# Third logits chunk behind PE's first transposes, undrained logits reads, ACT making POOL's mean factor

## The chip, the cores and the metric

The kernel runs on one core of one Trainium2 chip. Its engines work side by side and meet only through semaphores: PE (TensorE, matrix products and transposes), DVE (VectorE), ACT (ScalarE), POOL (GpSimd) and SP (SyncE, which here issues the DMAs). The metric is the device time of one execution in microseconds (us), as the median of several runs. All other times come from one execution that the hardware profiler recorded.

## The reference, cut to what matters

```python
h = maximum(layernorm(x), 0)               # x: 4096 x 128
R = adj + eye;  R = R / R.sum(-1)          # adj: 4096 x 4096
Z = 0;  Xf = Xa = h
for n in range(2):                         # two steps
    q = Xa @ W1.T @ W2.T;  k = Xa @ W3.T
    probs = softmax(q @ k.T)               # 4096 x 4096
    # per row: sort descending, keep while the sum of those before is under 0.9
    A = probs * keep;  A = A / A.sum(-1)
    Xf = R @ Xf
    Xa = A @ Xa
    Z = Z + Xf @ U1[n].T + Xa @ U2[n].T
out = x + layernorm(h + Z) * gain + shift
```

The costly part is the top-p mask: each row of 4096 probabilities is cut where the mass above reaches 0.9. The kernel does not sort. It guesses a threshold, measures how far it is off, corrects it, and settles the exact cut among the few values just below the corrected threshold.

## The kernel before

There are two steps (s = 0, 1). In each, the 4096 rows are 32 tiles of 128 rows, worked on as 16 pairs (p or pr is the pair, v = 0 or 1 the tile in it). A tile of unnormalised probabilities is 128 x 4096 in float32 in SBUF, in a ring of six buffers e. Each engine has its program written out by hand, slot by slot; slot p works on several pairs at once:

- PE makes the logits of pair p+1: eight chunks of 1024 columns (four for each tile), each of four float16 matmuls (L892, L893), in two PSUM buffers lg that alternate. Chunks 0 and 1 are made early, in the middle of the slot before; chunks 2 to 7 at the head of the slot. PE also transposes the masked pair p-1 (sixteen units of four transposes, L933, into the two buffers aux), multiplies the transposed pieces with the values (attend, L947), and works through the product with adj (propagate, L911 and L918), one 128 KB piece of adj at a time.
- DVE reads the logits out of PSUM (evacuate, L552), scaled and with the sign turned, with a running minimum over the chunks of a tile. Then it reads the results of attend (L695 to L702) and of propagate (L713 to L719). Then it treats pair p: two window passes for each tile (L567), each followed by eight MAX8 (L570), a search among the candidates found (L578 to L602), and the mask over each whole tile (L726).
- ACT takes the exponential of each tile of pair p+1 with its sum z (L412), and then measures two thresholds with four passes for the first (L421 counts, L429 sums the shortfall, for each tile) and two for the second (L421). Between these passes it copies the transposed units from PSUM to the buffers pt for PE (L447), two at a time.
- POOL turns a handful of numbers per row into the thresholds, in short instructions of one or two columns, each followed by a drain: first_threshold (L238 to L254) once the minimum and z of a tile are there; second_threshold once ACT has measured the first; after_second and window_top, which end with hi, the top of the window (L331), for which DVE waits ahead of its first window pass of the pair.

So a pair passes DVE (logits), ACT (exponential), POOL (first threshold), ACT (counts), POOL (second threshold), ACT (counts), POOL (hi) and DVE (window, mask), and POOL begins on pair p+1 when hi of pair p is out. The first threshold uses the mean of exp(logit) as it would be were all logits of the row at their mean: L244 and L245 form exp of minus (the tile's minimum plus the row's mean logit), held in mu_row (L521), with a power; L247 multiplies z with it.

The release of a PSUM buffer lg is told by the semaphores logits_read (first three chunks of a tile) and max_ready (the last one); max_ready also starts ACT and POOL on the tile. After each read of a chunk DVE drains, since the next chunk uses the minimum so far (L553). In the last slots of a step no logits are left to be made. In the first slots of the second step DVE and PE also project the features (L524).

A tile whose cut is not found among its candidates is searched again (retry, L648); that adds a window, a search and a mask.

## Time and profile before

| | |
|---|---|
| median of 3 runs | 1915.88 us (1913.55 to 1917.03) |
| the profiled execution | 1912.65 us, span 1910.8 us |
| DVE busy | 1634.7 us, 86% of the span |
| PE busy | 1571.2 us, 82% |
| ACT busy | 1296.0 us, 68% |
| POOL busy | 1276.7 us, 67%, in 2323 instructions |
| mean granted PE clock | 0.94 of full speed |
| chain that ended last | POOLq 34%, DVE 23%, issue 19%, PE 10% |

Shares of busy time are averages over two steps with different search lengths, over their starts and their ends. POOL's instructions are short and each is followed by a drain, so its busy share leaves out the time between them. "Idle before <- X" in a row is how long the engine had nothing to do ahead of that instruction, and what released it; "issue" there means that nothing the profile shows released it.

### The profile page before, as it was taken

Reading aid. Unit: us, or ns where it says so; the run is one execution under the profiler, and the core shown is the slowest. Engines: PE = TensorE matmul, PEld = TensorE weight load, DVE = VectorE, ACT = ScalarE, POOL = GpSimd, SP = SyncE. Lnnn points to the kernel's source line nnn. Section 1 sums busy time; section 2 is a strip of 40 time slices with the busy share of each in tenths; the row PEclk is TensorE's granted clock in tenths of the full one; section 3 lists DMA queues with packets and bytes.
Section 4 is the critical chain, followed back from the end, with each engine's and each line's share of the span. In section 5 each row is a group of like instructions: output and inputs, shape, how many; then the busy total and the mean of one; then the engine's idle time right before and its main releaser. Section 6 shows DMA issues by size and latency. Waiting matters only on the chain.

```text
span 1910.8 us, 37016 instructions
## 1 busy us (share of the span) xinstructions
PE 1571.2 (82%) x11874; PEld 1368.0 (72%) x11874; DVE 1634.7 (86%) x3626; ACT 1296.0 (68%) x1162; POOL 1276.7 (67%) x2323
## 2 busy tenths in 40 slices
PE   6658888889488889889499889888888888988864
PEld 2447777777477777778458778777777777887764
DVE  6489988988898888887657999999999999999977
ACT  5758777777377777776157677777767667777723
POOL 2477777777457777776006777777777777777753
PEclk9879999999799999999799999999999999999987
DMA  2322222222122222222001422222222222322221
GB/s 62 89 86 86 74 78 73 84 79 84 53 75 73 84 79 84 84 84 70 21 1 38 146 84 87 82 72 73 79 78 87 82 81 87 90 83 74 75 71 45
DMA packets 158450, 144.04 MB, mean 75 GB/s; under 512 B 16752, under 2 KB 157168, under 8 KB 158192
## 3 DMA queue, kind: packets, MB, share of 16 engines
q1 hardware_dynamic: 158192, 141.17, 25.1%
q8 instruction: 93, 1.52, 0.3%
q14 instruction: 165, 1.35, 0.2%
HBM read 139.00 MB, written 2.10 MB: 74 GB/s over the span
## 4 chain that ended last, share of the span: by engine, by line
POOLq 34%; DVE 23%; issue 19%; PE 10%; DVEq 6%; ACT 2%; DMA 2%; POOL 2%; ACTq 1%; SPq 0%
POOLq L205 31%; DVE e L552 7%; DVE cand L570 5%; DVE win L567 5%; PE pv L947 3%; PE sacc L911 3%; DVEq L633 2%; DMA s_ring<-in_adj_t 2%; DVE cand L591 1%; DVEq L611 1%; PE aux L933 1%; PE sacc L871 1%; DVE top L582 1%; ACT junk L429 1%; ACTq L423 1%
## 5 line engine op out<-in xcount | busy, mean ns | idle before, releaser
L447 ACT ACTIVATE pt<-aux 128x512 f32<-128x512 f32 x512 | 286.3, 595 | 333.0 <-PE aux L933 309.1
L421 ACT ACTIVATE junk<-e,stats 128x4096 uint8<-128x4096 f32 x128 | 474.7, 3709 | 30.9 <-POOL stats L253 26.5
L933 PE MATMUL aux<-ident,e 128*128 128x128 f32 x2048 | 322.4, 285 | 119.1 <-ACT pt L447 77.7
L412 ACT ACTIVATE e<-e,stats 128x4096 f32<-128x4096 f32 x64 | 237.4, 3710 | 183.0 <-DVE e L552 182.6
L570 DVE MAX8 cand<-win 128x8 f32<-128x256 f32 x1040 | 352.8, 411 | 9.5
L933 PEld LDWEIGHTS aux<-ident,e 128*128 128x128 f32 x2048 | 249.1, 147 | 137.0 <-ACT pt L447 76.3
L567 DVE SCALAR_TENSOR_TENSOR win<-e,stats 128x2048 f32<-128x2048 f32 x128 | 301.5, 2355 | 47.9 <-POOL stats L331 37.0
L947 PE MATMUL pv<-xaE,pt 128*128 128x129 f32 x2048 | 285.6, 285 | 55.8 <-DVE hE L702 55.8
L947 PE MATMUL pv<-hE,pt 128*128 128x129 f32 x2048 | 285.3, 284 | 51.1 <-DVE xaE L698 51.1
L911 PE MATMUL sacc<-hE,s_ring 128*128 128x129 f32 x2048 | 290.1, 281 | 39.6 <-DVE xf L714 33.4
L947 PEld LDWEIGHTS pv<-xaE,pt 128*128 128x128 f32 x2048 | 263.3, 200 | 64.5 <-DVE hE L702 62.5
L552 DVE TENSOR_SCALAR_CACHE_REDUCE e<-lg,mx 128x1024 f32<-128x1024 f32 x192 | 246.4, 1283 | 71.3 <-PE lg L893 47.1
L947 PEld LDWEIGHTS pv<-hE,pt 128*128 128x128 f32 x2048 | 263.3, 200 | 59.9 <-DVE xaE L698 57.9
L911 PEld LDWEIGHTS sacc<-hE,s_ring 128*128 128x128 f32 x2048 | 263.7, 196 | 48.8 <-DVE xf L714 33.8
L911 PE MATMUL sacc<-xf,s_ring 128*128 128x128 f32 x2048 | 288.3, 279 | 9.8 <-DMA s_ring<-in_adj_t 6.5
L726 DVE SCALAR_TENSOR_TENSOR e<-e,sm 128x4096 f32<-128x4096 f32 x65 | 291.5, 4484 | 3.1 <-issue 0.5
L911 PEld LDWEIGHTS sacc<-xf,s_ring 128*128 128x128 f32 x2048 | 260.6, 194 | 20.0 <-DMA s_ring<-in_adj_t 11.5
L429 ACT ACTIVATE junk<-e,stats 128x4096 uint8<-128x4096 f32 x64 | 237.4, 3710 | 0.7
L892 PE MATMUL lg<-k_hi,q 128*128 128x512 f16 x512 | 198.0, 387 | 29.3 <-DVE e L552 26.5
L893 PE MATMUL lg<-k_lo,q 128*128 128x512 f16 x512 | 196.6, 384 | 0.0
L892 PEld LDWEIGHTS lg<-k_hi,q 128*128 128x128 f16 x512 | 50.3, 98 | 115.9 <-DVE e L552 80.1
L244 POOL TENSOR_SCALAR stats<-stats,mu_row 128x1 f32<-128x1 f32 x64 | 22.6, 353 | 155.0 <-DVE e L552 143.5
(176 smaller groups left out, 2100.4 us busy)
## 6 DMA issues: line engine op xcount, KB each, us to landing
s_ring<-in_adj_t SPq DMA_DIRECT2D x1024, 128.0 KB, 2.1
e<-in_x SPq DMA_DIRECT2D x4, 512.0 KB, 6.0
out<-e SPq DMA_DIRECT2D x8, 256.0 KB, 2.3
win<-in_u_t SPq DMA_DIRECT2D x4, 64.0 KB, 1.9
ident<-in_ident SPq DMA_DIRECT2D x1, 64.0 KB, 5.8
w<-in_w_tt SPq DMA_DIRECT2D x1, 64.0 KB, 3.5
k_hi<-in_gain SPq DMA_DIRECT2D x1, 64.0 KB, 9.2
k_hi<-in_shift SPq DMA_DIRECT2D x1, 64.0 KB, 5.3
```

The lines of the kernel that those rows point to most:

```text
L205: pool.drain()
L421: a_(junk[:], ring(s, t)[:], ACT.Sign, bias=m[f"t{n}"][:, v:v + 1], scale=-1.0, accum_out=m[f"g{n}"][:, v:v + 1]).then_inc((g0_ready, g1_r ...
L429: a_(junk[:], ring(s, t)[:], ACT.Relu, bias=m["t0"][:, v:v + 1], scale=-1.0, accum_out=m["f"][:, v:v + 1]).then_inc(f_ready, 1)
L447: a_(pt[idx % NPT][:], aux[i % 2][:], ACT.Copy).then_inc(tiles_copied, 1)
L552: v_.tensor_scalar(buf[:, CH * c:CH * (c + 1)], lg[i % 2][:], -LS, mx[:, NCH * v + c - 1:NCH * v + c] if c > 0 else None, ALU.mult, ALU.mi ...
L567: op(v_.scalar_tensor_tensor(win[:], buf[:, cols], hi[:, v:v + 1], buf[:, cols], ALU.is_lt, ALU.mult, accum_out=lh[:, NWC * v + c:NWC * v ...
L570: v_.max(c3[:, v, WC // SEG * c + sg, :], win[:, SEG * sg:SEG * (sg + 1)])
L726: return v_.scalar_tensor_tensor(buf[:], buf[:], TS[:, v:v + 1], buf[:], ALU.is_ge, ALU.mult)
L892: mm(o, q, k_hi[:, cols], start=True, stop=False)
L911: last = mm(sacc[:, DE * m:DE * m + w], s_ring[n % AB][:, 256 * j + P * m:256 * j + P * (m + 1)], src_f[s][:, t * fw[s]:t * fw[s] + w], st ...
L933: last = tr(aux[q % 2][:, P * m:P * (m + 1)], buf[:, P * t:P * (t + 1)], ident[:])
L947: last = mm(pv[:, DE * v:DE * v + D + 1], buf[:, P * j:P * (j + 1)], row_tile(srcE[s], t, D + 1), start=t == 0, stop=t == T - 1)
```

## The change

Four edits:

- PE's order at the head of a slot. The third chunk of logits (number 2) came behind four units of transposes and six pieces of propagation; it now comes behind two units and one piece. Units 2 and 3 follow between the next chunks, then one piece of propagation behind each of the chunks 4 to 7, and the last three pieces behind all logits.
- DVE's reads of the logits. All eight chunks of a pair use one form, without the running minimum of the chunks before, and no drain between them. The minimum of a tile is made by a reduction over its four chunk minima (lowest): for tile 0 behind the fifth chunk, for tile 1 inside attended, behind the reciprocal there (in the first two slots behind the eighth chunk). So max_ready moves, and logits_read is now raised by every chunk.
- POOL's mean factor. mu_row has its sign turned; ACT forms the factor "over" with an Exp over one column ahead of each tile's large Exp; POOL's two instructions for it go, and the multiplication with z takes over the limit.
- The search. The target mass d is subtracted once from the mass above the window; the comparison that followed for each tile is now one instruction for both tiles, and a product and a sum are split over two rounds.

PE at the head of a slot of the first step, in the kernel before (aux: transposes, sacc: propagation, lg: logits; two chunks shown):

```order
L933 MATMUL aux<-ident,e 128x128 x8
L911 MATMUL sacc<-hE,s_ring 128x129 x6
L933 MATMUL aux<-ident,e 128x128 x4
L911 MATMUL sacc<-hE,s_ring 128x129 x4
L933 MATMUL aux<-ident,e 128x128 x4
L911 MATMUL sacc<-hE,s_ring 128x129 x2
L892 MATMUL lg<-k_hi,q 128x512
L893 MATMUL lg<-k_lo,q 128x512
L892 MATMUL lg<-k_hi,q 128x512
L893 MATMUL lg<-k_lo,q 128x512
L911 MATMUL sacc<-hE,s_ring 128x129 x2
```

The same place in the changed kernel, whose line numbers on PE are nine higher:

```order
L942 MATMUL aux<-ident,e 128x128 x8
L920 MATMUL sacc<-hE,s_ring 128x129 x2
L901 MATMUL lg<-k_hi,q 128x512
L902 MATMUL lg<-k_lo,q 128x512
L901 MATMUL lg<-k_hi,q 128x512
L902 MATMUL lg<-k_lo,q 128x512
L942 MATMUL aux<-ident,e 128x128 x4
L901 MATMUL lg<-k_hi,q 128x512
L902 MATMUL lg<-k_lo,q 128x512
L901 MATMUL lg<-k_hi,q 128x512
L902 MATMUL lg<-k_lo,q 128x512
L942 MATMUL aux<-ident,e 128x128 x4
```

Two units of transposes and five pieces of propagation (two matmuls each) that stood ahead of the third chunk now stand behind it.

DVE from the first logits chunk of a slot to its first window pass, in the kernel before (mx: chunk minima, stats: the tile's numbers):

```order
L552 TENSOR_SCALAR e0,mx<-lg0 128x1024
L552 TENSOR_SCALAR e0,mx<-lg1,mx 128x1024
L552 TENSOR_SCALAR e0,mx<-lg0,mx 128x1024
L552 TENSOR_SCALAR e0,stats0<-lg1,mx 128x1024
L552 TENSOR_SCALAR e1,mx<-lg0 128x1024
L552 TENSOR_SCALAR e1,mx<-lg1,mx 128x1024
L552 TENSOR_SCALAR e1,mx<-lg0,mx 128x1024
L552 TENSOR_SCALAR e1,stats0<-lg1,mx 128x1024
L695 RECIPROCAL sm<-pv 128x2
L698 TENSOR_TENSOR xaE<-pv,sm 128x2x128
L713 RECIPROCAL rinv<-sacc 128x2
L714 TENSOR_TENSOR xf<-sacc,rinv 128x256
```

In the changed kernel, a slot of the first step (up to the read of attend):

```order
L545 TENSOR_SCALAR e4,mx<-lg0 128x1024
L545 TENSOR_SCALAR e4,mx<-lg1 128x1024
L545 TENSOR_SCALAR e4,mx<-lg0 128x1024
L545 TENSOR_SCALAR e4,mx<-lg1 128x1024
L545 TENSOR_SCALAR e5,mx<-lg0 128x1024
L553 TENSOR_REDUCE stats2<-mx 128x1
L545 TENSOR_SCALAR e5,mx<-lg1 128x1024
L545 TENSOR_SCALAR e5,mx<-lg0 128x1024
L545 TENSOR_SCALAR e5,mx<-lg1 128x1024
L700 RECIPROCAL sm<-pv 128x2
L553 TENSOR_REDUCE stats2<-mx 128x1
L705 TENSOR_TENSOR xaE<-pv,sm 128x2x128
```

The minimum of the first tile, which ACT waits for, moves from the fourth chunk to a reduction behind the fifth, and that of the second tile to a reduction behind the reciprocal.

```diff
@@ POOL, first_threshold
-                pool.wait_ge(max_ready, s * T + t + 1)
-                op(ts(a, m["negm"], mu_row[:, t:t + 1], MU_MIN, ALU.add, ALU.max))
-                op(tt(a, INV_E, a, ALU.pow))
                 pool.wait_ge(z_ready, s * T + t + 1)
-                op(ts(a, z, a, None, ALU.mult))
+                op(ts(a, z, m["over"], MOST, ALU.mult, ALU.min))
@@ ACT, exp
                 act.wait_ge(max_ready, s * T + t + 1)
+                a_(m["over"][:, v:v + 1], m["negm"][:, v:v + 1], ACT.Exp, bias=mu_row[:, t:t + 1], scale=-1.0)
                 a_(buf[:], buf[:], ACT.Exp, bias=m["negm"][:, v:v + 1], scale=-1.0,
                    accum_out=m["z"][:, v:v + 1]).then_inc(z_ready, 1)
@@ DVE, evacuate
-                    v_.tensor_scalar(buf[:, CH * c:CH * (c + 1)], lg[i % 2][:], -LS,
-                                     mx[:, NCH * v + c - 1:NCH * v + c] if c > 0 else None, ALU.mult, ALU.min,
-                                     accum_out=low).then_inc(max_ready if last else logits_read, 1)
-                    dve.drain()
+                v_.tensor_scalar(ring(s, 2 * pr + v)[:, CH * c:CH * (c + 1)], lg[n % 2][:], -LS, None, ALU.mult, ALU.min,
+                                 accum_out=mx[:, i:i + 1]).then_inc(logits_read, 1)
+                if i == NCH:
+                    dve.drain()
+                    lowest(pr, 0)
+
+            def lowest(pr, v):
+
+                v_.tensor_reduce(stat[pr % 3]["negm"][:, v:v + 1], mx[:, NCH * v:NCH * (v + 1)], AX.X, ALU.min
+                                 ).then_inc(max_ready, 1)
@@ DVE, window_search
-                        v_.tensor_tensor(A1[:, a:b], LH[:, a:b], d[:, a:b], ALU.is_le)
+                        v_.tensor_tensor(A1[:, a:b], LH[:, a:b], d[:, a:b], ALU.subtract)
                     if r == 1:
-                        v_.scalar_tensor_tensor(V8[:, a:b], A1[:, a:b], 4.0, V8[:, a:b], ALU.mult, ALU.add)
+                        v_.tensor_scalar(A2[:, a:b], A1[:, a:b], 0.0, 4.0, ALU.is_le, ALU.mult)
+                    if r == 2:
+                        v_.tensor_tensor(V8[:, a:b], V8[:, a:b], A2[:, a:b], ALU.add)
...
-                for v in tiles:
-                    c = slice(NTOP * v, NTOP * v + w)
-                    v_.scalar_tensor_tensor(wn[:, c], pre[:, c], d[:, v:v + 1], top[:, c], ALU.is_le, ALU.mult)
+                op(v_.scalar_tensor_tensor(by_two(wn, w)[:, a:b], by_two(pre, w)[:, a:b], 0.0, by_two(top, w)[:, a:b],
+                                           ALU.is_le, ALU.mult))
@@ DVE, attended
                 op(v_.reciprocal(inv, z3[:, :, D]))
+                if pr + 3 < PAIRS:
+                    lowest(pr + 3, 1)
@@ PE, slot
                     transposed(0, 1)
-                    propagated(3)
-                    transposed(2)
-                    propagated(2)
-                    transposed(3)
                     propagated(1)
                     logits(s, p + 1, 2)
-                    propagated(1)
+                    transposed(2)
                     logits(s, p + 1, 3)
-                    logits(s, p + 1, 4)
-                    propagated(1)
-                    logits(s, p + 1, 5)
-                    logits(s, p + 1, 6)
-                    logits(s, p + 1, 7)
+                    transposed(3)
+                    for n in range(4, 2 * NCH):
+                        logits(s, p + 1, n)
+                        propagated(1)
+                    propagated(TAIL_RX - 5)
```

## Rows read from the trace of the kernel before

**Rows 1.** Waits: engine and line, what for, total us, times, longest.
```profile
DVE win L567 <- POOL stats L331: 37.0, 3, 23.2
```
**Rows 2.** DVE in time, first step: start us, us, instruction, [idle before, releaser].
```profile
149.32 2.35 DVE L567 SCALAR_TENSOR_TENSOR win<-e,stats 128x2048 f32<-128x2048 f32 x1
...
408.87 2.35 DVE L567 SCALAR_TENSOR_TENSOR win<-e,stats 128x2048 f32<-128x2048 f32 x1
...
436.36 4.49 DVE L726 SCALAR_TENSOR_TENSOR e<-e,sm 128x4096 f32<-128x4096 f32 x1
...
445.64 1.23 DVE L552 TENSOR_SCALAR_CACHE_REDUCE e<-lg 128x1024 f32<-128x1024 f32 x1
...
450.58 1.28 DVE L552 TENSOR_SCALAR_CACHE_REDUCE e<-lg,mx 128x1024 f32<-128x1024 f32 x1 [2.23 <-PE lg L893]
...
460.79 2.35 DVE L567 SCALAR_TENSOR_TENSOR win<-e,stats 128x2048 f32<-128x2048 f32 x1
```
**Rows 3.** POOL in time, from one hi to the next in the first step.
```profile
405.68 0.73 POOL L331 TENSOR_SCALAR stats<-stats 128x1 f32<-128x1 f32 x2 [0.18 <-issue]
406.60 0.29 POOL L244 TENSOR_SCALAR stats<-stats,mu_row 128x1 f32<-128x1 f32 x1 [0.18 <-issue]
...
407.79 0.30 POOL L247 TENSOR_SCALAR stats<-stats 128x1 f32<-128x1 f32 x1 [0.17 <-issue]
...
408.97 2.34 POOL L249 TENSOR_SCALAR stats<-stats 128x1 f32<-128x1 f32 x1 [0.16 <-issue]
...
413.36 0.27 POOL L253 TENSOR_SCALAR stats<-stats 128x1 f32<-128x1 f32 x1 [0.16 <-issue]
...
436.46 4.43 POOL L294 TENSOR_TENSOR stats<-stats 128x2 f32<-128x2 f32 x1
...
457.88 0.74 POOL L331 TENSOR_SCALAR stats<-stats 128x1 f32<-128x1 f32 x2 [0.18 <-issue]
```
**Rows 4.** ACT in time: first count of the same pair, and its last sum.
```profile
413.66 3.71 ACT L421 ACTIVATE junk<-e,stats 128x4096 uint8<-128x4096 f32 x1
...
431.99 0.20 ACT L429 ACTIVATION_READ_ACCUMULATOR junk<-e,stats 128x1 f32 x1
```
**Rows 5.** DVE in time, first window passes of pair 0 in both steps.
```profile
94.48 2.35 DVE L567 SCALAR_TENSOR_TENSOR win<-e,stats 128x2048 f32<-128x2048 f32 x1 [23.15 <-POOL stats L331]
...
1040.88 2.35 DVE L567 SCALAR_TENSOR_TENSOR win<-e,stats 128x2048 f32<-128x2048 f32 x1
...
1046.11 2.38 DVE L567 SCALAR_TENSOR_TENSOR win<-e,stats 128x2048 f32<-128x2048 f32 x1
```
**Rows 6.** POOL in time beside these window passes.
```profile
94.64 2.36 POOL L244 TENSOR_SCALAR stats<-stats,mu_row 128x1 f32<-128x1 f32 x1 [0.19 <-issue]
...
1046.09 0.31 POOL L252 TENSOR_SCALAR stats<-stats 128x1 f32<-128x1 f32 x1 [0.17 <-issue]
1046.56 2.06 POOL L253 TENSOR_SCALAR stats<-stats 128x1 f32<-128x1 f32 x1 [0.16 <-issue]
```
**Rows 7.** DVE in time, second step: first and last of 14 windows, one slot's chunks.
```profile
1094.02 2.35 DVE L567 SCALAR_TENSOR_TENSOR win<-e,stats 128x2048 f32<-128x2048 f32 x1
...
1345.85 1.23 DVE L552 TENSOR_SCALAR_CACHE_REDUCE e<-lg 128x1024 f32<-128x1024 f32 x1
...
1356.04 1.28 DVE L552 TENSOR_SCALAR_CACHE_REDUCE e<-lg,mx 128x1024 f32<-128x1024 f32 x1 [0.18 <-issue]
...
1359.07 2.35 DVE L567 SCALAR_TENSOR_TENSOR win<-e,stats 128x2048 f32<-128x2048 f32 x1
...
1782.87 2.35 DVE L567 SCALAR_TENSOR_TENSOR win<-e,stats 128x2048 f32<-128x2048 f32 x1
```
**Rows 8.** PE in time, a unit of transposes late in the slot.
```profile
428.06 0.66 PE L933 MATMUL aux<-ident,e 128*128 128x128 f32 x4 [1.13 <-ACT pt L447]
```
**Rows 9.** The page's groups of instructions: busy us, mean ns of one, idle before.
```profile
L570 DVE MAX8 cand<-win 128x8 f32<-128x256 f32 x1040 | 352.8, 411 | 9.5
```
**Rows 10.** DVE in time, a reduction of two columns of four.
```profile
429.75 0.16 DVE L578 TENSOR_REDUCE sm<-lh 128x2 f32<-128x4 f32 x1
```

More of the change, by code:

```diff
@@ L92, in top_p_graph_mix @@
         cst = sb("cst", [P, 16])
-        STATS = ("negm", "z", "f", "g0", "g1", "hi", "d", "t0", "t1", "sig", "slope", "bend", "l0", "rd", "mid", "gap",
+        STATS = ("negm", "over", "z", "f", "g0", "g1", "hi", "d", "t0", "t1", "sig", "slope", "bend", "l0", "rd", "mid", "gap",
                  "sq", "rise", "rt", "rest", "step", "a", "b", "c")
@@ L208, in _ @@
             tt, ts = g_.tensor_tensor, g_.tensor_scalar
-            for c, val in enumerate((-0.5, 2.718281828459045, math.exp(-Z10 * ZROOT), LNR, 0.5, -1.0, math.exp(-1.0))):
+            for c, val in enumerate((-0.5, 2.718281828459045, math.exp(-Z10 * ZROOT), LNR, 0.5, -1.0)):
                 g_.memset(cst[:, c:c + 1], val)
             pool.drain()
-            NEGH, EULER, KROOT, SMALL, HALF, NEG1, INV_E = (cst[:, c:c + 1] for c in range(7))
+            NEGH, EULER, KROOT, SMALL, HALF, NEG1 = (cst[:, c:c + 1] for c in range(6))
             def rstd(n):
@@ L537, in projected, with evacuate @@
                 last.then_inc(proj_read, 1)
-            def evacuate(s, pr, v, chunks=range(NCH)):
-                t = 2 * pr + v
-                gt = s * T + t
-                buf = ring(s, t)
-                negm = stat[pr % 3]["negm"][:, v:v + 1]
-                for c in chunks:
-                    i = gt * NCH + c
-                    if gt >= RING:
-                        dve.wait_ge(tiles_transposed, 8 * (gt - RING) + 2 * (c + 1))
-                    dve.wait_ge(logits_ready, i + 1)
-                    last = c == NCH - 1
-                    low = negm if last else mx[:, NCH * v + c:NCH * v + c + 1]
-                    v_.tensor_scalar(buf[:, CH * c:CH * (c + 1)], lg[i % 2][:], -LS,
-                                     mx[:, NCH * v + c - 1:NCH * v + c] if c > 0 else None, ALU.mult, ALU.min,
-                                     accum_out=low).then_inc(max_ready if last else logits_read, 1)
+            def evacuate(s, pr, i):
+                v, c = divmod(i, NCH)
+                gt = s * T + 2 * pr + v
+                n = gt * NCH + c
+                if gt >= RING:
+                    dve.wait_ge(tiles_transposed, 8 * (gt - RING) + 2 * (c + 1))
+                dve.wait_ge(logits_ready, n + 1)
+                v_.tensor_scalar(ring(s, 2 * pr + v)[:, CH * c:CH * (c + 1)], lg[n % 2][:], -LS, None, ALU.mult, ALU.min,
+                                 accum_out=mx[:, i:i + 1]).then_inc(logits_read, 1)
+                if i == NCH:
                     dve.drain()
+                    lowest(pr, 0)
+            def lowest(pr, v):
+                v_.tensor_reduce(stat[pr % 3]["negm"][:, v:v + 1], mx[:, NCH * v:NCH * (v + 1)], AX.X, ALU.min
+                                 ).then_inc(max_ready, 1)
             c3 = cand[:].rearrange("p (v s m) -> p v s m", v=2, m=8)
@@ L571, in window, with by_two @@
                     dve.drain()
+            def by_two(buf, w):
+                return buf[:].rearrange("p (v c) -> p v c", v=2)[:, :, 0:w]
             def window_search(s, k, tiles):
@@ L673, in retry @@
                 window_search(s, pr % 3, (v,))
+                dve.drain()
                 op(ts(B1, DONE, -1.0, 1.0, ALU.mult, ALU.add))
@@ L731, in slot @@
                 if p + 1 < PAIRS and (s, p) != (1, 0):
-                    evacuate(s, p + 1, 0)
-                    evacuate(s, p + 1, 1)
+                    for i in range(2 * NCH):
+                        evacuate(s, p + 1, i)
+                    if p < 2:
+                        dve.drain()
+                        lowest(p + 1, 1)
                 if (s, p) == (1, -1):
                     for c in range(CHUNKS):
-                        evacuate(s, 1, c // NCH, [c % NCH])
+                        evacuate(s, 1, c)
+                        if c == CHUNKS - 1:
+                            dve.drain()
+                            lowest(1, 1)
                         projected(c)
@@ L874, in chunk_read @@
             def chunk_read(idx):
-                tile, c = divmod(idx, NCH)
-                if c == NCH - 1:
-                    pe.wait_ge(max_ready, tile + 1)
-                else:
-                    pe.wait_ge(logits_read, (NCH - 1) * tile + c + 1)
+                pe.wait_ge(logits_read, idx + 1)
             def logits(s, pr, i):
```

10 lines of the change are left out of this document (5 added, 5 removed).

## The prediction, made before the changed kernel was run

> **What bounds the kernel now.** I read the list of waits first, then one slot of each step engine by engine in order of time. All times are microseconds of the profiled execution, by the start column.
>
> In the first step DVE looks like the bound. In [rows 2] it opens pair p's first window at 408.87, masks from 436.36, starts to read the next logits at 445.64 and opens the next window at 460.79. Only one idle time above a quarter of a microsecond lies in between: 2.23 for the third logits chunk. Window to window is 51.92 here, and (460.79 - 149.32) / 6 = 51.91 over six slots.
>
> POOL and ACT have a loop of their own that is just as long. [Rows 3, 4] give one turn: POOL ends the top of the window (hi, L331) at 405.68 + 0.73 = 406.41; it makes the first threshold by 413.36 + 0.27 = 413.63 (7.22 after hi); ACT starts to count at 413.66, runs four passes with copies between them and has the last sum at 431.99 + 0.20 = 432.19 (18.53); POOL has the next hi at 457.88 + 0.74 = 458.62 (26.43). Together 0.03 + 7.22 + 18.53 + 26.43 = 52.21. DVE hardly waits for it, only three times in the program [rows 1], because in [rows 2, 3] hi comes 2.2 to 2.5 before the window. So whatever DVE gains beyond some 2 a slot meets this loop.
>
> **The change part by part.**
>
> *POOL's mean factor.* Two instructions go, from 406.60 to 407.79 in [rows 3]: 1.19 off the loop, were nothing else to move. ACT gets a one-column Exp ahead of each large one. No row shows that form; it lies between the accumulator read of 0.20 [rows 4] and, as a cautious end, the 0.66 of four PE transposes [rows 8], and below nothing it cannot be, as it is added work. I take 0.3. In an ordinary slot it costs nothing: ACT then waits for the threshold anyway. At the start of each step it lies on the path, twice.
>
> *Third chunk.* PE's order puts five groups of propagation and two of transposes behind it. But PE itself is paced by ACT's copies: in [rows 8] it waits 1.13 for one at 428.06, and DVE reads the third chunk 22.5 later. Should the threshold come later against the window, as I find below, the same transpose, 14.4 behind the first counting pass as today, comes some 22 after the window, and the third chunk at 22 + 22.5 less seven groups at up to 0.66, which is 40 to 42 after it. DVE would want it at 36.77 + 2.6 = 39.4. So of the 2.23 DVE may get back anything from nothing to nearly all.
>
> *No drain, one form of read.* The spacing is 1.46. Instructions of DVE without a drain between them overlap: MAX8 takes 411 ns alone, but 1040 of them kept DVE busy for 352.8, which is 0.34 each [rows 9], so 0.07 is regained at a joint. A chunk then needs about 1.23 plus what PE makes it wait; I take 1.25. The ends are 1.15 (all of the joint and the read hidden) and 1.46 (nothing gained). Seven gaps give 7 x 0.21 = 1.5; the two reductions give back 0.16 each [rows 10], and the drain ahead of the first about as much as one of them. Net 1.1 a slot.
>
> A sentence of the Trainium skill speaks against this item: VectorE: DVE Perf Modes, section "The DRAIN you can't avoid", holds that the pipe is flushed between DVE instructions whether or not one puts semaphores there, so that leaving a drain out saves nothing. By it the spacing stays 1.46; the MAX8 row disagrees, and the case stands below as a rival.
>
> *The search.* One 32-column instruction less, one two-column one more: between +0.1 and -0.3, I take -0.1.
>
> *The lowest value of each tile, and so the exponential.* The first tile's exponential waits for the fifth chunk, not the fourth: 1.25 + 0.3 later. Hidden in ordinary slots; at the start of each step it is exposed, 1.2 net of closer spacing. With the two small Exps the first window of a step comes 1.8 later; in the second step half of that is hidden under projections.
>
> **What the faster DVE meets.** In the first step DVE could go to 36.7 + 12.1 = 48.8, or 51 with the third chunk late. The loop would be 52.2 - 1.2 = 51.0 if its stalls stayed. They don't: once DVE waits for hi, its window pass starts 0.03 after hi (at 94.48 in [rows 5]) and POOL's first instruction 0.16 behind it, inside the pass (at 94.64 in [rows 6], 2.36 in place of 0.29). Behind that POOL needs about 3.3 for the six others (5.84 from 407.79 to 413.63, less 2.07 of stall and 0.45 for the first) and, the second pass being 5.2 behind the first, is caught by that too. The trace has exactly that sequence once, where the window opened late at 1040.88 and the two removed instructions lay ahead of it: the last one is caught at 1046.56 for 2.06 and the threshold comes at 1048.62, 7.74 after the window [rows 5, 6]. So the threshold is at hi + 7.77, not hi + 7.22 - 1.19 = hi + 6.0: the second lockout takes back 1.75 and more. The loop is 7.77 + 0.03 + 18.53 + 26.43 = 52.8, or down to 52.0 as POOL, now nearer to the masks, loses less to them; I take 52.3, against 51.91. Eleven such slots: +4. Three slots that DVE paces (the first pair's, the one with a retried tile and the one behind it) gain 1.0 to 3.2 each: -6.5. The step's start: +1.8. First step: about -0.5.
>
> In the second step DVE needs 52.99 - 1.2 = 51.8. With DVE late by 0.2 to 4 against hi only one lockout falls on the threshold, the loop is near 51, and DVE sets the pace. The first slot decides: its loop has no copies between ACT's passes and is short, so that DVE should open its second window about 1 behind hi. Then 14 slots at -1.2 give -17; the start +0.9. Sum: -0.5 + 0.9 - 17 = -17 (rounded), from the profiled execution's 1912.65 (span 1910.8) to 1896. The median of the runs is 1915.88, 3.2 more; on that scale 1899.
>
> **The rivals.**
> - *Second step also bound by POOL.* DVE is ready before hi from its start, each threshold is locked out twice, and the pace is 52.4, not 51.8: 14 x 0.6 = 8 less is gained, 1907. For it: the two paces are only 0.6 apart. Against: the short first slot.
> - *No second lockout.* POOL's seven instructions slip through with one stall, the first step runs at 52.3 - 1.75 = 50.5, and 12 slots gain 21 more: 1878. For it: 5.2 between two window passes is only a few tenths less than POOL needs. Against: the sequence at 1046.56.
> - *Dropped drains give nothing.* DVE's spacing stays 1.46, the second step keeps 52.9, the first is as forecast: 1915, no change. Against it: MAX8.
> - *One POOL instruction more is caught.* In [rows 5, 6] the sixth instruction starts at 1046.09 and the second pass at 1046.11: it slips through by 0.02. If the pass starts first, that instruction is caught and the last one follows: 0.46 more in every slot in which DVE waits for hi, and the loop of 52.8 to 52.9 then binds both steps. First step +0.5 x 12 = +6, second nothing gained: 1921. It decides from 0.02 on.
>
> **How the numbers follow.** Forecast 0.42, with its own range 1892 to 1905; second step POOL-bound 0.20; no second lockout 0.13; drains give nothing 0.10; one more caught 0.10; anything else that costs time (another tile retried since Exp on ACT rounds otherwise than POOL's power) 0.05. A measurement tells about 0.2% (3.8) from no change, so faster means under 1912. Faster: 0.42 + 0.13 and 0.17 of the 0.20 = 0.72. Same: 0.10, 0.03 and 0.01 of the last two = 0.14. Slower: 0.14. The range 1878 to 1916 leaves out half of the case without a second lockout and the two cases above no change.
>
> **What would show it.** In the first step DVE waits about 1 or more for hi at every window, where it waits nowhere today; POOL's first instruction of a pair takes 2.3 and its last one 2; ACT's first count starts 7.7 to 7.8 after hi; window to window is 52.0 to 52.8; the third chunk still makes DVE wait somewhat. In the second step there is no wait for hi but at its two ends, chunks lie 1.25 apart, and window to window is 51.5 to 52. It is wrong if the threshold comes at hi + 6 in the first step, if chunks stay 1.4 apart, or if the number of retried tiles changes.

## The result, and the profile after

| | before | after |
|---|---|---|
| median of 6 runs each, on one chip | 1917.38 us (1913.55 to 1918.97) | 1911.06 us (1908.52 to 1913.87) |
| ratio | | 0.9971, 95% interval 0.9960 to 0.9982 |
| the profiled execution, its span | 1912.65, 1910.8 us | 1911.28, 1909.5 us |
| mean granted PE clock | 0.940 | 0.928 |
| DVE busy, POOL busy | 1634.7, 1276.7 us | 1619.3, 1224.8 us |

The change gained 0.29%, where -0.9% had been forecast as the likeliest. DVE has 15.4 less to do and POOL 51.9, and nearly none of it reached the end. (The profiled execution of before lies 4.7 under the median of its runs here, so the two traces alone differ by 1.3; what follows is about these 1.3.)

The list of waits of the changed kernel says where DVE now stands still: engine and line, what for, us in all, times, longest.

```profile
DVE e L545 <- PE lg L902: 65.3, 55, 3.0
DVE win L566 <- POOL stats L328: 48.5, 16, 27.5
```

The second answers to [rows 1], which had 3 times: DVE now waits for hi in nearly every slot of the first step. The first was 50.3 before. By DVE's rows about 27 of it now lies in the second step's slots, where it was about 4.

**First step: the pace as forecast.** POOL of the changed kernel, in order of time, from the hi that answers to the one at 405.68 in [rows 3] to the next:

```profile
402.69 0.74 POOL L328 TENSOR_SCALAR stats<-stats 128x1 f32<-128x1 f32 x2 [0.18 <-issue]
403.62 2.36 POOL L244 TENSOR_SCALAR stats<-stats 128x1 f32<-128x1 f32 x1 [0.19 <-issue]
...
408.68 2.46 POOL L249 TENSOR_SCALAR stats<-stats 128x1 f32<-128x1 f32 x1 [0.17 <-issue]
411.30 0.27 POOL L250 TENSOR_SCALAR stats<-stats 128x1 f32<-128x1 f32 x1 [0.16 <-issue]
...
455.22 0.74 POOL L328 TENSOR_SCALAR stats<-stats 128x1 f32<-128x1 f32 x2 [0.18 <-issue]
```

DVE in the same slot: its read of the third chunk, and the window that answers to the one at 408.87 in [rows 2]:

```profile
393.27 1.23 DVE L545 TENSOR_SCALAR_CACHE_REDUCE e<-lg 128x1024 f32<-128x1024 f32 x1 [2.95 <-PE lg L902]
...
403.47 2.35 DVE L566 SCALAR_TENSOR_TENSOR win<-e,stats 128x2048 f32<-128x2048 f32 x1 [0.87 <-POOL stats L328]
```

DVE waits 0.87 for hi and opens its window 0.04 behind it; POOL's first instruction falls into that window pass (2.36) and its sixth into the second (2.46). The threshold is at 411.57, 8.14 behind hi. The next hi is 52.53 behind this one.

**Second step: not as forecast.** PE of the changed kernel at the head of a slot, in order of time:

```profile
1390.60 0.61 PE L920 MATMUL sacc<-xf,s_ring 128*128 128x128 f32 x4
1394.65 0.61 PE L901 MATMUL lg<-k_hi,q 128*128 128x512 f16 x1 [3.43 <-DVE e L545]
1395.05 0.63 PE L902 MATMUL lg<-k_lo,q 128*128 128x512 f16 x1
...
1396.33 1.06 PE L942 MATMUL aux<-ident,e 128*128 128x128 f32 x4
1397.18 0.63 PE L901 MATMUL lg<-k_hi,q 128*128 128x512 f16 x1
```

DVE in the same slot, its first five chunks (what answers to [rows 7]):

```profile
1393.35 1.23 DVE L545 TENSOR_SCALAR_CACHE_REDUCE e<-lg 128x1024 f32<-128x1024 f32 x1
...
1394.50 1.22 DVE L545 TENSOR_SCALAR_CACHE_REDUCE e<-lg 128x1024 f32<-128x1024 f32 x1
...
1396.66 1.22 DVE L545 TENSOR_SCALAR_CACHE_REDUCE e<-lg 128x1024 f32<-128x1024 f32 x1 [0.93 <-PE lg L902]
...
1399.22 1.23 DVE L545 TENSOR_SCALAR_CACHE_REDUCE e<-lg 128x1024 f32<-128x1024 f32 x1 [1.33 <-PE lg L902]
...
1401.20 1.22 DVE L545 TENSOR_SCALAR_CACHE_REDUCE e<-lg 128x1024 f32<-128x1024 f32 x1 [0.75 <-PE lg L902]
```

And busy time by stretches (busy us and instructions of PE, weight loads, DVE, ACT, POOL; then the granted clock, the DMA share and GB/s), in the changed kernel:

```profile
1382.00:1391.00 9.00, 9.00 (x83) 9.00 (x81) 8.44 (x11) 5.36 (x6) 8.11 (x7) 1.00 0.46 133
1394.60:1400.30 5.70, 5.65 (x18) 3.21 (x19) 3.44 (x5) 0.91 (x2) 3.70 (x14) 0.50 0.00 0
1400.30:1407.00 6.70, 6.70 (x48) 5.23 (x46) 5.71 (x15) 4.48 (x6) 2.46 (x8) 1.00 0.27 79
```

The same view of the kernel before, in the same slot, from the end of PE's work ahead of the third chunk:

```profile
1398.30:1400.30 2.00, 0.40 (x4) 0.20 (x2) 1.29 (x3) 0.58 (x1) 1.29 (x6) 1.00 0.65 199
1400.30:1408.50 8.20, 7.21 (x36) 3.50 (x36) 7.15 (x11) 3.79 (x2) 5.62 (x19) 1.00 0.12 33
```

PE has nothing to do for 3.43 ahead of the third chunk, since that chunk's buffer is free only when DVE has read the first. Behind it the granted clock is 0.50, the lower of its two levels (1.2 of 2.4 GHz), until 1400.3. A chunk and the four transposes behind it then take PE 1397.18 - 1394.65 = 2.53, and DVE, which needs 1.2, waits 0.93 + 1.33 + 0.75 = 3.0. PE of the kernel before at this place:

```profile
1396.76 1.06 PE L911 MATMUL sacc<-xf,s_ring 128*128 128x128 f32 x8
1397.65 0.60 PE L933 MATMUL aux<-ident,e 128*128 128x128 f32 x4
1398.09 0.61 PE L911 MATMUL sacc<-xf,s_ring 128*128 128x128 f32 x4
1400.33 0.39 PE L892 MATMUL lg<-k_hi,q 128*128 128x512 f16 x1 [1.63 <-DVE e L552]
```

It was idle for 1.63, and the clock stayed at 1.00 while PE made the chunks. It fell later, once they were made (PE, and the stretch behind it):

```profile
1411.51 2.09 PE L947 MATMUL pv<-xaE,pt 128*128 128x129 f32 x8 [2.85 <-DVE hE L702]
1411.40:1414.70 3.30, 3.19 (x15) 3.19 (x16) 3.04 (x6) 3.16 (x3) 2.99 (x3) 0.50 0.00 0
```

So the kernel before has the lower clock too, in eleven of the fourteen slots in which the second step reads the chunks of pairs 2 to 15; but it begins 11.2 to 13.9 behind a slot's first read, when all eight chunks are made, and makes none of them late. In the changed kernel it falls where DVE waits for chunks: in twelve of these slots, from 0.8 ahead of the first read to 2.1 behind it.

In the first two such slots of the changed kernel the clock stayed at 1.00 as well (behind 1.95 and 3.30 of idle time), and they took 51.1 and 52.0 from first chunk to first chunk; the eleven behind them have late chunks and took 52.9 to 53.9. Windows in the second step, the first and the last of 14:

```profile
1088.11 2.35 DVE L566 SCALAR_TENSOR_TENSOR win<-e,stats 128x2048 f32<-128x2048 f32 x1
...
1781.61 2.35 DVE L566 SCALAR_TENSOR_TENSOR win<-e,stats 128x2048 f32<-128x2048 f32 x1
```

(1781.61 - 1088.11) / 13 = 53.35, against 52.99 in [rows 7].

### The profile page after: what moved, and what is told of

It is laid out like the page before. It is cut to its first block, busy times and chain, and to the rows that moved or that the text cites. A ratio compares the mean times of both kernels' runs of the same rounds, so it can differ in the third digit from the quotient of the medians.

```text
span 1909.5 us, 36674 instructions
## 1 busy us (share of the span) xinstructions
PE 1558.8 (82%) x11874; PEld 1380.7 (72%) x11874; DVE 1619.3 (85%) x3695; ACT 1309.0 (69%) x1226; POOL 1224.8 (64%) x2194
## 4 chain that ended last, share of the span: by engine, by line
POOLq 32%; DVE 23%; issue 21%; PE 12%; DVEq 8%; POOL 2%; DMA 1%; SPq 0%; ACT 0%; ACTq 0%
POOLq L205 30%; DVE cand L569 7%; DVE win L566 7%; DVEq L637 3%; PE sacc L920 3%; PE lg L901 2%; PE lg L902 2%; DVE cand L596 2%; DVEq L614 2%; DVE e L545 1%; DVE top L585 1%; PE aux L942 1%; POOLq L280 1%; DVEq L570 1%; DVEq L586 1%
## 5 line engine op out<-in xcount | busy, mean ns | idle before, releaser
L942 PE MATMUL aux<-ident,e 128*128 128x128 f32 x2048 | 329.6, 290 | 179.1 <-ACT pt L445 142.6
L942 PEld LDWEIGHTS aux<-ident,e 128*128 128x128 f32 x2048 | 254.8, 150 | 211.8 <-issue 113.1
L545 DVE TENSOR_SCALAR_CACHE_REDUCE e<-lg 128x1024 f32<-128x1024 f32 x256 | 309.1, 1223 | 71.5 <-PE lg L902 65.3
L920 PEld LDWEIGHTS sacc<-hE,s_ring 128*128 128x128 f32 x2048 | 269.4, 198 | 49.6 <-DVE xf L721 33.2
L920 PE MATMUL sacc<-xf,s_ring 128*128 128x128 f32 x2048 | 283.9, 277 | 7.6 <-DMA s_ring<-in_adj_t 5.5
L956 PE MATMUL pv<-xaE,pt 128*128 128x129 f32 x2048 | 273.4, 277 | 19.1 <-DVE hE L709 18.9
L956 PEld LDWEIGHTS pv<-xaE,pt 128*128 128x128 f32 x2048 | 251.9, 193 | 23.9 <-DVE hE L709 22.0
L901 PE MATMUL lg<-k_hi,q 128*128 128x512 f16 x512 | 206.9, 404 | 56.0 <-DVE e L545 55.6
L902 PE MATMUL lg<-k_lo,q 128*128 128x512 f16 x512 | 206.2, 403 | 0.0
L244 POOL TENSOR_SCALAR stats<-stats 128x1 f32<-128x1 f32 x64 | 47.7, 745 | 207.3 <-ACT e L410 199.2
L901 PEld LDWEIGHTS lg<-k_hi,q 128*128 128x128 f16 x512 | 52.7, 103 | 103.9 <-DVE e L545 65.5
```

The source lines that it names most:

```text
L545: v_.tensor_scalar(ring(s, 2 * pr + v)[:, CH * c:CH * (c + 1)], lg[n % 2][:], -LS, None, ALU.mult, ALU.min, accum_out=mx[:, i:i + 1]).then ...
L901: mm(o, q, k_hi[:, cols], start=True, stop=False)
L902: last = mm(o, q, k_lo[:, cols], start=False, stop=True)
L920: last = mm(sacc[:, DE * m:DE * m + w], s_ring[n % AB][:, 256 * j + P * m:256 * j + P * (m + 1)], src_f[s][:, t * fw[s]:t * fw[s] + w], st ...
L942: last = tr(aux[q % 2][:, P * m:P * (m + 1)], buf[:, P * t:P * (t + 1)], ident[:])
L956: last = mm(pv[:, DE * v:DE * v + D + 1], buf[:, P * j:P * (j + 1)], row_tile(srcE[s], t, D + 1), start=t == 0, stop=t == T - 1)
```

## The experiments

My theory: (a) PE's new order in the second step leaves PE idle ahead of the third chunk, its clock falls, and that takes back what DVE gained; (b) in the first step the lockouts of POOL's first threshold (instructions of POOL that are issued inside a window pass and end only with it) set the pace. Rivals: the later minimum of the first tile, which delays the exponential; or the order as such. In the table, "scaled" is DVE's read of the propagation; beside the medians it gives the mean time from hi to hi, by POOL's rows: over 11 slots of the first step (pairs 2 to 8 and 10 to 15) and over 14 of the second (pairs 1 to 15).

| kernel | median us | ratio to before, 95% | first step | second step |
|---|---|---|---|---|
| before | 1916 to 1919 | | 52.2 | 52.9 |
| the change | 1911.06 | 0.9971 (0.9960 to 0.9982) | 52.3 | 53.2 |
| old PE order in the second step | 1890.02 | 0.9865 (0.9849 to 0.9882) | 52.3 | 51.8 |
| spare matmuls in the second step | 1887.12 | 0.9846 (0.9830 to 0.9863) | 52.3 | 51.4 |
| PE order alone | 1944.54 | 1.0147 (1.0130 to 1.0164) | 53.5 | 54.2 |
| scaled behind the wait for hi | 1884.04 | 0.9829 (0.9812 to 0.9845) | 50.2 | 52.9 |
| DVE's reads and search alone | 1922.81 | 1.0019 (1.0008 to 1.0031) | 52.5 | 53.4 |
| POOL's mean factor alone | 1915.53 | 0.9982 (0.9970 to 0.9995) | 52.2 | 52.9 |
| old PE order in both steps | 1882.15 | 0.9826 (0.9804 to 0.9848) | 51.4 | 51.6 |
| old order there, and drains again | 1901.14 | 0.9914 (0.9894 to 0.9934) | 52.4 | 52.7 |
| old order there, scaled moved | 1871.62 | 0.9751 (0.9727 to 0.9775) | 50.2 | 51.9 |
| spare matmuls, scaled moved | 1868.59 | 0.9737 (0.9715 to 0.9758) | 50.2 | 51.5 |

**PE's old order in the second step.** The edit, on the changed kernel:

```diff
+                    if s == 0:
+                        transposed(0, 1)
                         propagated(1)
+                        logits(s, p + 1, 2)
...
+                    else:
+                        transposed(0, 1)
+                        propagated(3)
+                        transposed(2)
+                        propagated(2)
+                        transposed(3)
+                        propagated(1)
+                        logits(s, p + 1, 2)
...
```

> The changed kernel with PE's old order at the head of the slots of the second step only. Theory (idle PE): in the changed kernel PE stands idle for 3.4 us ahead of the third chunk in the second step, its granted clock is then 0.50 for 5.7 us, and chunks 3 to 5 come late. With the old order PE has 3 us more work there, the clock stays at 1.0, chunk spacing falls to 1.2 to 1.3, window to window in the second step falls from 53.35 to 51.5 to 52.0, and the time from 1911 to 1887 to 1895. Rival (late minimum): what costs is that the first tile's minimum waits for the fifth chunk, so that POOL waits 3 us for the exponential; that is still so, and the second step stays at 53 or more, 1908 or more. First step as in the changed kernel by both: 52.0 to 52.6.

Measured 1890.02. So the order costs 1.4 a slot there. That alone does not tell the clock from the order.

**Spare work for PE.** The new order is kept, and PE gets matmuls to do while it would wait; their sums go to columns that nothing reads:

```diff
                     propagated(1)
+                    for n in range(12 if s == 1 and behind else 0):
+                        mm(sacc[:, 384:512], ident[:], ident[:], start=False, stop=False, skip_group_check=True)
                     logits(s, p + 1, 2)
```

> The changed kernel with twelve matmuls of no use ahead of the third chunk in the second step, into columns of PSUM that nothing reads: same order, same waits, only PE's idle time is filled (about 2.6 of 3.4 us). Theory (idle PE): the granted clock stays at 1.0 for chunks 2 to 4, window to window 51.5 to 52.2, time 1887 to 1897, although PE does more work. Rival (late minimum): no change, 1908 to 1913. Rival (order itself, the two units of transposes between chunks hold the chunks up): spacing of chunks 3 and 4 stays above 2.0 and the time above 1905.

Measured 1887.12. PE of this kernel in the same slot (L1003: the spare matmuls):

```profile
1383.78 2.84 PE L1003 MATMUL sacc<-ident 128*128 128x128 f32 x24
1387.39 0.39 PE L901 MATMUL lg<-k_hi,q 128*128 128x512 f16 x1 [0.76 <-DVE e L545]
...
1388.70 0.38 PE L901 MATMUL lg<-k_hi,q 128*128 128x512 f16 x1
```

Two stretches of it, in the columns told above:

```profile
1385.50:1387.80 2.30, 1.54 (x13) 1.15 (x12) 2.16 (x5) 0.00 (x0) 1.73 (x5) 1.00 0.02 4
1387.80:1394.00 6.20, 6.20 (x40) 4.36 (x39) 5.90 (x12) 2.52 (x4) 3.81 (x16) 1.00 0.09 28
```

With 0.76 of idle time in place of 3.43 the clock stays at 1.00, a chunk and its transposes take 1387.39 to 1388.70, 1.31 in place of 2.53, and DVE has no wait for logits in most slots. The order is the same as in the changed kernel and the minimum comes at the same place, so neither is the cause by itself: it is PE's idle time and the clock behind it. Added work made the kernel 1.3% faster.

In this kernel the clock stays at 1.00 through all fourteen slots. With the old order it falls in thirteen of them, but 10.5 to 14.0 behind the first read, when the chunks are made as in the kernel before, and the step runs at 51.8, against 51.4 here and 53.2 in the changed kernel. Most of the loss is thus in where the clock falls; what the 0.4 between these two kernels is made of, no run here tells.

The Trainium skill tells of this pattern, in TensorE: Matmul & The Clock Gate, section "HAM oscillation — how this bites in real kernels": where PE waits between bursts, each next burst can start at the lower clock. The trace agrees (0.50 behind the wait of 3.43), with the difference that PE waits here for DVE to free a buffer, not for a DMA.

**PE's order alone.** The kernel before, with the new order in both steps and nothing else:

```diff
                     transposed(0, 1)
-                    propagated(3)
-                    transposed(2)
-                    propagated(2)
-                    transposed(3)
                     propagated(1)
                     logits(s, p + 1, 2)
-                    propagated(1)
+                    transposed(2)
                     logits(s, p + 1, 3)
...
```

> The kernel before with PE's new order alone. Theory (idle PE): in the second step PE idles for more than 3 us ahead of the third chunk, the clock falls to 0.50 and DVE waits for chunks 3 to 5, so window to window rises from 52.99 to 54 to 55.5; in the first step the third chunk is no longer waited for, DVE runs into hi, the first threshold with two more POOL instructions is locked out twice (8.9 after hi), and window to window is 52.5 to 53.5 against 51.91. Together 1930 to 1955 against 1917. Rival (the third chunk is a gain in itself): first step 2 us a slot less, second unchanged, 1885 to 1895.

Measured 1944.54, 1.5% slower. DVE of this kernel in the second step:

```profile
1421.30 1.29 DVE L552 TENSOR_SCALAR_CACHE_REDUCE e<-lg,mx 128x1024 f32<-128x1024 f32 x1 [0.60 <-PE lg L893]
1423.86 1.28 DVE L552 TENSOR_SCALAR_CACHE_REDUCE e<-lg,mx 128x1024 f32<-128x1024 f32 x1 [1.27 <-PE lg L893]
```

The same 2.56 between two chunks as in the changed kernel, 1.3 a slot in the second step. In the first step DVE comes earlier, waits for hi at nearly every window, and POOL's first threshold moves from 7.1 to 8.8 behind hi: 1.3 a slot there too. An edit meant to spare DVE a wait costs in both steps.

**Scaled behind the wait for hi.** On the changed kernel, DVE's read of the propagation moves from ahead of the wait for hi to behind it, so that 0.76 of other work lies between hi and the window pass:

```diff
+                if 0 <= p < PAIRS:
+                    dve.wait_ge(hi_ready, s * PAIRS + p + 1)
                 if rx_units(p - 1):
                     scaled(s, rx_units(p - 1)[-1])
                 if 0 <= p < PAIRS:
-                    dve.wait_ge(hi_ready, s * PAIRS + p + 1)
```

> The changed kernel with one move on DVE: the read of the propagate result (two short instructions, about 0.75 us) stands behind the wait for hi and not ahead of it, so that in the first step the window pass starts some 0.7 after hi. Theory (lockouts): POOL's first instruction then runs free, one lockout falls on the first threshold and not two, it is out 5.4 to 6.1 after hi in place of 8.13, and window to window in the first step falls from 52.3 to 50.0 to 50.8; second step as in the changed kernel (53.35, +-0.3). Time 1884 to 1894. Rival (the loop's length does not depend on the lockouts): first step within 0.7 of 52.3, the window later by 0.7, 1909 to 1920.

Measured 1884.04. POOL of this kernel in the first step:

```profile
398.04 0.74 POOL L328 TENSOR_SCALAR stats<-stats 128x1 f32<-128x1 f32 x2 [0.18 <-issue]
398.97 0.29 POOL L244 TENSOR_SCALAR stats<-stats 128x1 f32<-128x1 f32 x1 [0.18 <-issue]
...
400.14 1.88 POOL L246 TENSOR_SCALAR stats<-stats 128x1 f32<-128x1 f32 x1 [0.16 <-issue]
...
404.07 0.27 POOL L250 TENSOR_SCALAR stats<-stats 128x1 f32<-128x1 f32 x1 [0.17 <-issue]
```

And DVE:

```profile
398.82 0.17 DVE L720 RECIPROCAL rinv<-sacc 128x2 f32<-128x2 f32 x1 [1.88 <-POOL stats L328]
399.06 0.42 DVE L721 TENSOR_TENSOR xf<-sacc,rinv 128x256 f32<-128x256 f32 x1
399.58 2.35 DVE L566 SCALAR_TENSOR_TENSOR win<-e,stats 128x2048 f32<-128x2048 f32 x1
```

Two of POOL's instructions have now begun before the window pass does, the third is caught (1.88), and the seventh ends before the second pass begins, some 5.2 behind the first. The threshold is at 404.34, 5.56 behind hi in place of 8.14, and the first step runs at 50.2: 2.1 a slot for the order of two pieces of DVE's work. DVE now waits 1.88 for hi, so POOL's loop sets this pace still. That is (b). The second step keeps its late chunks and most of its length. (The slots in the table come from the profiled execution, 1889.25, which is the longest of this kernel's four; the others took 1883 to 1884.)

**DVE's part alone, and POOL's part alone**, both on the kernel before with its PE order. The first takes the change's edits of evacuate, lowest, attended and window_search:

```diff
-                    v_.tensor_scalar(buf[:, CH * c:CH * (c + 1)], lg[i % 2][:], -LS,
-                                     mx[:, NCH * v + c - 1:NCH * v + c] if c > 0 else None, ALU.mult, ALU.min,
...
-                    dve.drain()
+                v_.tensor_scalar(ring(s, 2 * pr + v)[:, CH * c:CH * (c + 1)], lg[n % 2][:], -LS, None, ALU.mult, ALU.min,
+                                 accum_out=mx[:, i:i + 1]).then_inc(logits_read, 1)
...
```

> The kernel before with DVE's part of the change alone: one form of chunk read, no drains between chunks, the minimum by a reduction, and the search with one subtraction. PE's order and POOL's mean factor are as before. Theory (the chunk spacing falls to 1.15 to 1.31 from about 1.46, and POOL's loop with its two extra instructions then sets the pace in both steps): chunks as told, DVE waits for hi at most windows, the first threshold at 8.3 to 9.2 behind hi, window to window 52.4 to 53.4 in the first step (51.9 before) and 52.0 to 52.8 in the second (52.99 before): 1903 to 1925 beside 1916 for before. Rival (DVE's gain is worth its full 1.2 in the second step, where POOL does not bind): second step 51.6 to 51.9, 1895 to 1902. Rival (a read without a drain costs what one with a drain costs): spacing 1.4 to 1.5, time within 3 of before.

The second takes those of first_threshold and exp:

```diff
-                op(ts(a, m["negm"], mu_row[:, t:t + 1], MU_MIN, ALU.add, ALU.max))
-                op(tt(a, INV_E, a, ALU.pow))
...
+                    a_(m["over"][:, v:v + 1], m["negm"][:, v:v + 1], ACT.Exp, bias=mu_row[:, t:t + 1], scale=-1.0)
```

> The kernel before with POOL's mean factor made by ACT, and nothing else. Theory (DVE sets the pace in both steps of the kernel before, so a shorter POOL loop finds nobody waiting): hi comes 3 or more ahead of DVE's window instead of 2.2 to 2.5, window to window stays 51.9 in the first step and 52.8 to 53.0 in the second; the starts change by under 1: 1911 to 1918 beside 1916. Rival (POOL's loop did set the pace in the first step too, DVE following it through the ring of e): first step down by 0.5 to 1.2 a slot, 1900 to 1908. Rival (the small Exp on ACT costs more than the two instructions of POOL): 1919 to 1925.

Measured 1922.81 (0.2% slower) and 1915.53 (0.2% faster). With DVE's part alone the eight chunks take 9.1 where PE keeps up, as hoped. But DVE does not wait for hi at most windows, as I expected; it does so only where a step starts or ends, and what it waits for is the third chunk. POOL of that kernel in the second step:

```profile
1414.06 0.75 POOL L331 TENSOR_SCALAR stats<-stats 128x1 f32<-128x1 f32 x2 [0.18 <-issue]
...
1416.63 2.59 POOL L248 TENSOR_TENSOR stats<-stats,cst 128x1 f32<-128x1 f32 x1
...
1421.68 2.39 POOL L253 TENSOR_SCALAR stats<-stats 128x1 f32<-128x1 f32 x1 [0.17 <-issue]
```

And DVE's window of the same pair:

```profile
1416.45 2.35 DVE L568 SCALAR_TENSOR_TENSOR win<-e,stats 128x2048 f32<-128x2048 f32 x1
```

The window opens 1.64 behind hi (1414.81), nearer than the 2.0 to 3.8 of before, and the threshold's nine instructions no longer fit between the two window passes: both catch one, the threshold is at 9.26 behind hi, and the step goes from 52.9 to 53.4, longer than the 52.0 to 52.8 that I expected. In the ten of 14 slots of the second step with two instructions caught (threshold 8.9 to 9.3 behind hi) DVE then waits 1.8 to 4.3 for the third chunk; in the four with one caught (6.6 to 7.0) it doesn't wait. I read this as POOL's loop reaching DVE by way of ACT's counts and copies and PE's transposes ahead of that chunk.

With POOL's part alone the first threshold of the second step is out 5.9 behind hi on the mean, in place of 6.9, but hi comes 3.1 ahead of DVE's window in place of 2.9, so only 0.2 of it is left there. The step keeps its 52.9; where the rest goes, no run here shows.

**Both together without PE's order.** The changed kernel with the old order of PE in both steps:

```diff
                     transposed(0, 1)
+                    propagated(3)
+                    transposed(2)
+                    propagated(2)
+                    transposed(3)
                     propagated(1)
                     logits(s, p + 1, 2)
-                    transposed(2)
+                    propagated(1)
...
```

> The changed kernel with PE's order of before in both steps, so DVE's and POOL's parts of the change together, without PE's. Theory (POOL's loop with its lockouts sets the first step's pace in the changed kernel, at 52.1 to 52.6 a slot, and PE's order matters there only as long as DVE is late): DVE's wait for the third chunk in the first step is 1 to 3 longer, it comes 0.5 to 3 behind hi instead of waiting for it, the first threshold then comes 5.5 to 7.8 behind hi, and window to window is 51.0 to 52.4; second step as with the old order there alone, 51.0 to 52.0: 1878 to 1893. Rival (the first step needs the new order to keep DVE off the path): first step 52.6 to 54, 1894 to 1912.

Measured 1882.15, in the theory's range. Of the parts +0.2% and -0.2% alone, together -1.7%: each is worth next to nothing without the other. I read this as two loops of nearly one length, of which each part shortens one. And the order of PE, added to the two, costs 1.45% by the ratios, some 28. By hi of the second step's first pair (1026.3 here, 1035.4 in the changed kernel) a third of it arises in the first step, where the old order's late third chunk lets DVE open its window 1.6 to 3.0 behind hi, with POOL ahead of it: the threshold is 6.7 behind hi on the mean, in place of 8.0.

**Drains put back.** The kernel with the old order in the second step, and one line more behind each read of a chunk:

```diff
                                  accum_out=mx[:, i:i + 1]).then_inc(logits_read, 1)
+                dve.drain()
```

> The changed kernel with PE's order of before in the second step (the kernel of the experiment on the old order, 1890 us) and a drain of DVE behind every chunk read. Theory (a drain between two reads keeps them from overlapping): chunks 1.4 to 1.5 apart where PE is not late, 10.0 to 10.3 for the eight in place of 9.0 to 9.1; second step, which DVE paces there, longer by 0.9 to 1.2 a slot; first step, where DVE waits 0.5 to 0.9 for hi, longer by up to 0.4 a slot: 1902 to 1912. Rival (the drain happens between two instructions of DVE anyway, so one written out costs nothing but its place in the queue): spacing 1.15 to 1.31 as without it, 1887 to 1894.

Measured 1901.14 against 1890.02, by the ratios 0.5% apart; a little less than expected. DVE of this kernel in the second step:

```profile
1338.79 1.22 DVE L545 TENSOR_SCALAR_CACHE_REDUCE e<-lg 128x1024 f32<-128x1024 f32 x1
...
1340.21 1.23 DVE L545 TENSOR_SCALAR_CACHE_REDUCE e<-lg 128x1024 f32<-128x1024 f32 x1 [0.18 <-issue]
...
1341.62 1.23 DVE L545 TENSOR_SCALAR_CACHE_REDUCE e<-lg 128x1024 f32<-128x1024 f32 x1 [0.18 <-issue]
```

A chunk each 1.41 or 1.42, against 1.15 to 1.31 without. The eight take 10.0 in place of 9.1 in the kernel that it was made from (10.2 before), so most of what they gained is the drains' and little the form of read. In the Trainium skill, VectorE: DVE Perf Modes, section "The DRAIN you can't avoid", two sentences bear on this, both on the flush behind an instruction and not on a drain that a program writes out; the prediction named the first alone. One has the next instruction wait until the pipe is empty, the other says that one which is not held starts earlier. The trace agrees with the second: in the changed kernel the reads at 1393.35 and 1394.50 take 1.23 and start 1.15 apart.

**Two versions that beat both kernels.** Scaled moved behind the wait for hi by the diff above, with one cure each for the second step: the old order there (the diff of the first experiment), or the spare matmuls (that of the second).

> The changed kernel with PE's order of before in the second step and DVE's read of propagation (scaled) moved behind its wait for hi in both steps. Theory (the two losses found are independent: lockouts of POOL's first threshold in the first step, PE's idle time and low clock in the second): first step as with scaled moved alone, 50.0 to 50.5 a slot; second step as with the old order alone, 51.0 to 52.0; 1858 to 1872. Rival (with DVE faster in the second step POOL is late there as well and the move does not help it, or the move delays the next slot of PE): second step 52 to 53, 1873 to 1885.

> The changed kernel with twelve spare matmuls of 128 columns ahead of the third logits chunk in the second step (their sums are never read) and scaled moved behind the wait for hi in both steps. Theory: first step 50.0 to 50.5 a slot, second step 51.0 to 52.0 with PE at full clock at the head of each slot and no wait of DVE for logits: 1855 to 1870. Rival (the order of PE itself, not its idle time and clock, costs the second step its pace once POOL's first threshold is no longer in the way): second step 52 to 53.5, 1872 to 1885.

Measured 1871.62, at the upper end of its range, and 1868.59: 2.5% and 2.6% faster than before. The two losses are nearly independent, as (a) and (b) have it: by the products of the single ratios 0.9725 and 0.9706 were due, and 0.9751 and 0.9737 were measured.

## Why the prediction failed, step by step

- *The step that failed: "In the second step DVE needs 52.99 - 1.2 = 51.8."* It rests on "a chunk then needs about 1.23 plus what PE makes it wait; I take 1.25". What PE makes DVE wait was priced for the first step alone. In the kernel before, PE comes to the third chunk of the second step at about the time at which its buffer is free: over the fourteen slots named above it is idle there for 0 to 1.63 (1.63 in the slot shown). The change moves five pieces of propagation (1397.65 - 1396.76 for two of them, 0.45 each, in PE's rows of before shown above) and two units of transposes (1398.09 - 1397.65, 0.44 each) behind the third chunk, 3.1 in all, so idle time of 3.1 to 4.7 was to be read ahead. It is 3.3 to 4.3 in thirteen of the fourteen slots, the clock falls in twelve of them, and in these DVE waits 1.6 to 3.1 for late chunks: the step runs at 53.2, not 51.8. I looked at PE's order for what comes sooner, and not for what PE has left to do while it waits, and no rival had the clock in it. In the 14 slots from pair 1 to 15 the forecast -17 became (53.24 - 52.91) x 14 = +4.6. With the first step's -5.1 (below), +0.8 from there to the second step's first hi, -2.3 for the slot behind that, with its short loop, and +0.8 at the end, this makes the 1.3 between the two traces.
- *The drains and the form of read:* right, and a little better than forecast. Eight chunks take 9.0 where PE keeps up, from 10.2; with PE's old order the second step runs at 51.6 to 51.8, which is what was forecast. The DVE and POOL terms were sound there; PE's was missing. The search, taken at -0.1, was not run apart.
- *The first step's pace:* forecast 52.3, measured 52.1 to 52.6. But two sizes inside it were off and cancelled: the sixth instruction is caught too (the case called "one POOL instruction more is caught", decided by 0.02), so the threshold is 8.14 behind hi, not 7.77; and from the end of the counts to the next hi POOL needs 25.4 to 26.0, not 26.4 (the slot in [rows 3, 4] is at the upper end of the 25.5 to 26.4 that the kernel before takes there). That the catch binds the second step, as that rival had it, did not come about.
- *The first step's sum:* forecast -0.5, measured -5.1 (hi of pair 15 at 902.4 before and 897.3 after). Two terms were off. Eleven slots were to lose 4 against 51.91, read from the first six slots; over all eleven before runs at 52.2, so they lost 1.3. And the start, forecast at +1.8, came 0.5 sooner; among the kernels run here the first hi lies anywhere from 92.4 to 95.8, so a part of this is chance. The three slots that DVE paces gained 5.8 of 6.5.
- *POOL's mean factor:* the small Exp takes 0.29 and starts the large one 0.20 later; taken at 0.3. By itself the factor is worth 0.18%.
- *The third chunk in the first step:* forecast "anything from nothing to nearly all" of 2.23; DVE still waits 2.95 there. That DVE would wait for hi and lock POOL out was right; that the edit itself brings this about, and so costs in the first step (51.4 with the old order, 52.3 with the new), I had not drawn from it.

What is left open: why the second step's clock stays up behind 3.30 of idle time in one slot of the changed kernel and falls behind 3.29 to 3.31 in five others, and behind 2.85 in the kernel before; no run here was made for that.

## What to carry to other kernels

Where work is moved behind a wait, read what the waiting engine has left to do in front of it: here 3.4 of PE's idle time took its clock to 0.50 for the very matmuls that DVE waited for, which cost more than the idle time itself, while the same fall behind the chunks made none of them late. A mean granted clock (0.940 and 0.928) does not tell the two apart. Where two loops are nearly of one length, test the edits to each together as well: here each alone showed 0.2%, one of them as a loss, and both 1.7%. And where one engine's wait is released by another whose next instructions contend with what was waiting, put short work of another kind between them.

## What was not expected of the hardware

A wait of DVE that ends exactly with POOL's result is worse than coming late: a window that opens 0.04 behind hi gives a threshold 8.14 behind it, one that opens 0.80 behind it gives 5.56, with the same seven instructions. And spare matmuls that keep PE busy for 2.84 a slot gain 1.8 a slot in the second step, as the clock behind them is 1.00 and not 0.50.
